# A Fourier layer's head: loads on three queues, the input's modes first, line products behind the lone modes, next weights later

## The chip, the cores and the metric

One core of a Trainium2 chip. The core has five engines with an instruction stream each: TensorE (PE; its weight loads are shown apart, as PEld), VectorE (DVE), ScalarE (ACT), GpSimd (POOL) and SyncE (SP). They meet on semaphores. The instruction streams also issue DMAs: SP and ACT on hardware queues of their own, POOL on a software queue. The metric is the time of one launch on the device, in microseconds; less is better.

## The reference, cut to what matters

A Fourier neural operator turns each of 64 images of 64x64 into 64x64 tokens; the tokens then pass an attention and a mixture of experts, which the change does not touch. The part it touches is the first of four Fourier layers.

```python
h = concat([x, grid_x, grid_y]); h = conv1x1(h, p_w, p_b)       # 3 -> 32 channels
for i in range(4):
    x_ft = rfft2(h)                                             # only 2*12*12 modes are used
    lo, hi = x_ft[:, :, :12, :12], x_ft[:, :, -12:, :12]
    out_ft = 0; out_ft[:12, :12] = lo x w_lo[i]; out_ft[-12:, :12] = hi x w_hi[i]   # per mode, 32x32 channels
    x1 = irfft2(out_ft)
    x1 = relu(conv1x1(x1, w1_w[i], w1_b[i]))
    h = h + conv1x1(x1, w2_w[i], w2_b[i])
h = conv1x1(relu(conv1x1(h, q1_w, q1_b)), q2_w, q2_b)
```

The Fourier transform is done as matmuls with cosine and sine tables. As `conv1x1` and the transform commute, the first layer's modes are those of the one-channel input, spread over channels, plus modes of the two grid channels that are known ahead.

## The kernel before

`operator_stage` (the four layers) is one program per engine; the order in it is written out by hand and engines wait on counting semaphores. The work runs in eight phases (a layer and half of the images each) of twelve chunks (`c`, one x-mode each). A chunk goes through these steps: `rs_load` (SP, L286) brings old modes into `rs`; `add_modes` (PE, L725) multiplies them by the previous layer's `w2`; `modes_add` (DVE, L567) adds them into `spec`; `mix` (PE, L739) multiplies by the chunk's spectral weights in `wch`; `mixed_evac` (ACT, L419) copies to `zc`; `out_modes` (PE, L752) multiplies by `w1`; `modes_out` (ACT, L430 to L433) copies to `zo`; `z_store` (SP, L298) writes them to DRAM, and `zt_load` (SP, L304) brings the whole phase back, turned, as `zt`. Then pairs of image rows are transformed back: `inverse_x` (PE, L773), `field_evac` (DVE, L595), `inverse_y` (PE, L784), `rectified` (ACT, L456), `modes_forward` (PE, L659), `to_q` (PE, L812) and so on; the chunks of the next phase are spread between the pairs of this one.

The spectral weights of a chunk (384 KB) come by `w_load` on POOL: one DMA of 128 rows (L387) and two of 64 (L389) into one of four buffers, once `mix` has left it. POOL then negates half of them in `negate` (L395). POOL's order is load of chunk c, then negation of chunk c-1.

Phase 0 has nothing beside it: its twelve chunks are the lone modes. Before them stands a setup:

- SP issues every load of the head: the table `tab`, the input `xin` in four DMAs (L257: 256 KB each, in pieces of 128 bytes), then 27 constants (L252). PE, DVE and POOL wait for the constants together (`const_ld` at 16 x `N_CONST`).
- PE: `x0_f`, the input's first transform (L677); the constants' products (L682 to L687) with DVE copies ahead of them (L497 to L505) and DVE masks behind them (L522 to L528); `x0_mm`, the input's second transform (L694), which needs two DVE transposes (L516) of the first; the grid product (L701), copied by DVE to `gridq` (L540). ACT copies the modes (L412), SP writes them to DRAM and reads them back by chunk.
- `line(i)` (PE, L712; 16 of them) are products of the raw input's lines, each added by DVE to `gridq` in `line_evac` (L545). Four stand before the chunks and one in each of the twelve chunks. They need nothing of the chunks, and the first `inverse_x` waits for all of them since they share PSUM banks.

Of the kernel before, what the change touches and what calls it, by code (L numbers as in the profile page):

```python
# [15 lines left out]
S = 64  # L16
C = 32
L = 4
MODES = 12
# [10 lines left out]
PAIRS = ROUNDS // 2  # L30
UNITS = 4
HALF = 6 * B
# [111 lines left out]
def operator_stage(nc, A, scratch, h_d, kept, idt):  # L144

    with ExitStack() as ctx:
# [3 lines left out]
        def sem(name):  # L150
            return ctx.enter_context(nc.semaphore(name))
# [68 lines left out]
        N_CONST = 10 + 4 + 2 + 4 * 3  # L220

        z_d, r_d, x_d = (scratch[n] for n in ("z", "r", "x"))

# [21 lines left out]
        def forward(n):  # L245

            return 0 <= n < ROUNDS * (L - 1)

        @block.sync
        def _(sp):  # L250
            def const(dst, src):
                sp.dma_start(dst, src).then_inc(const_ld, 16)  # L252

            const(tab[:, :], A["table"][:, 0:T_FG])
            for j in range(2):
                for x2 in range(2):
                    sp.dma_start(xin[64 * j:64 * j + 64, x2:S:2, :], A["xt"][64 * x2:64 * x2 + 64, :, 32 * j:32 * j + 32]  # L257
                                 ).then_inc(x_ld, 16)
            const(fg, A["table"][0:4, T_FG:T_GR].rearrange("p (i n) -> p i n", i=4))
            const(grid, A["table"][:, T_GR:T_ID])  # L260
            const(wg[:, :, :], A["w2"].rearrange("l o i -> o l i"))
            const(q1t[:, :], A["q1t"])
            const(pc[:, :], A["pc"])
            const(pg[:, :], A["pt"])
            const(b2t[:, :], A["b2t"])
            const(q1b[:, :], A["q1b"])
            const(q2c[:, :], A["q2c"])
            for i in range(4):
                const(q2b[32 * i:32 * i + 32, :], A["q2b"])
            sp.wait_ge(zeroed, 1)  # L270
            const(b1c[0:C, 0, :], A["b1t"])
            const(b1c[64:64 + C, 1, :], A["b1t"])
            for i in range(4):
                k = 32 * (i % 2)
                const(w1all[32 * i:32 * i + 32, :, k:k + 32], A["w1t"].rearrange("l i o -> i l o"))
                const(w2all[32 * i:32 * i + 32, 1:L, k:k + 32], A["w2t"].rearrange("l i o -> i l o")[:, 0:L - 1, :])
                const(w2all[32 * i:32 * i + 1, 0, k:k + 32], A["pt"][0:1, :])
            sp.wait_ge(x0_ev, 1)
            sp.dma_start(x_d, rr0).then_inc(x0_st, 16)

# [96 lines left out]
        @block.gpsimd  # L377
        def _(pool):
            g = nc.gpsimd
            g.memset(w1all[:, :, :], 0.0)  # L380
            g.memset(b1c[:, :, :], 0.0)
            g.memset(w2all[:, :, :], 0.0).then_inc(zeroed, 1)
            def w_load(c):
# [12 lines left out]

            for c in range(4):
                w_load(c)
            g.memset(rs[:, :, :], 0.0).then_inc(zeroed, 1)
            pool.wait_ge(const_ld, 16 * N_CONST)  # L400
            for c in range(4):
                negate(c)
            for c in range(4, MODES * PHASES):
                w_load(c)
                if c > 4:
                    negate(c - 1)
            negate(MODES * PHASES - 1)

        @block.scalar
        def _(act):  # L410
            act.wait_ge(x0_mm, 1)
            nc.scalar.copy(rr0.rearrange("p (j g n) -> p g j n", j=2, g=2),  # L412
                           ps[0:48, 4:6, 0:HALF].rearrange("p g (j n) -> p g j n", j=2)).then_inc(x0_ev, 1)
# [76 lines left out]
        def _(dve):  # L490
            v = nc.vector
            v.memset(ps[:, 4:6, :], 0.0).then_inc(ps_zero, 1)
            v.memset(pcs[:, 1, :], 0.0)
            dve.wait_ge(const_ld, 16 * N_CONST)

            for yh in range(2):
# [17 lines left out]
            dve.wait_ge(x0_f, 1)  # L514
            for j in range(2):
                last = v.transpose(init_modes[:, 16 * j:16 * j + 16, :].rearrange("p b c -> p (b c)"),  # L516
                                   ps[:, 6 + j, :].rearrange("p (x b) -> p b x", b=16))
            last.then_inc(x0_t, 1)

            dve.wait_ge(rep_mm, 1)  # L520
            for yh in range(2):
# [21 lines left out]
            def line_evac(i):  # L543
                dve.wait_ge(lin_mm, i + 1)
                v.tensor_tensor(qacc[:, i, :], ps[:, 4 + i % 2, :], gridq, ALU.add).then_inc(lin_ev, 1)  # L545
# [62 lines left out]
            for i in range(4):  # L608
                line_evac(i)
            for c in range(MODES):  # L610
                modes_add(c)
                line_evac(4 + c)
            field_evac(0)
            for pair in range(PAIRS * L):
                now = spectral_at(pair)
# [37 lines left out]
        def _(pe):  # L653
# [25 lines left out]
            last.then_inc(x0_f, 1)  # L679
            pe.wait_ge(rep_ok, 2)  # L680
            for i in range(2 * L):
                mm(ps[:, 0, MID * i:MID * i + MID], w2r[:, P * i:P * i + P], q1t[:, :], start=True, stop=True)  # L682
# [6 lines left out]
            pe.wait_ge(x0_t, 1)  # L689
            pe.wait_ge(ps_zero, 1)  # L690
            for ri in range(2):
                for g in range(2):
                    rows = slice(64 * g, 64 * g + 64)
                    last = mm(ps[0:64, 4 + g, 0:HALF].rearrange("p (b k) -> p b k", k=MODES), ex[ri][rows, :],  # L694
                              init_modes[rows, :, 12 * ri:12 * ri + 12], start=(ri == 0), stop=(ri == 1))
            last.then_inc(x0_mm, 1)
            pe.wait_ge(setup_ok, 1)
            pe.wait_ge(xt_ok, 1)
            for w in range(4):
# [121 lines left out]
                last.then_inc(h_mm, 1)  # L821

            pe.wait_ge(x0_ev, 1)
            for i in range(4):
# [12 lines left out]
            pe.wait_ge(lin_ev, PAIRS)  # L837
            pe.wait_ge(zo_ev, MODES)
# [930 lines left out]
```

## Time and profile before

| | |
|---|---|
| median of three runs | 1501.5 us (1500.0 to 1502.77) |
| the profiled execution | 1499.17 us |
| its span in the profile | 1497.3 us |
| busy share of the span | PE 89%, DVE 66%, ACT 43%, POOL 19% |

Times in the profile count from the start of its span. The granted clock is TensorE's, as a share of full speed. An idle stretch of an engine is given with what ended it. A DMA share above 1 means that packets overlapped on the DMA engines.

### The profile page before, as it was taken

The numbers are of one execution on the slowest core, as the hardware profiler recorded it, in microseconds if no ns is written. First come the engines' busy times: TensorE is split into PE (matmuls) and PEld (weight loads), VectorE is DVE, ScalarE is ACT, GpSimd is POOL, SyncE is SP. The second block draws the span as 40 slices with busy tenths as digits, with TensorE's granted clock in tenths as the row PEclk, the third lists the DMA queues.
The fourth block names the chain that finished last, engine by engine and source line by source line (L and its number), as shares of the span: only waits on it lengthen the run. The fifth ranks groups of instructions, "written<-read, shape, count | busy, mean of one in ns | idle before, by whom it ended". The sixth has DMA issues, their size and how long they took to land. (4 is left out here: it accounts for less than half of the span.)

```text
span 1497.3 us, 45372 instructions
## 1 busy us (share of the span) xinstructions
PE 1327.4 (89%) x20004; PEld 568.0 (38%) x20004; DVE 987.4 (66%) x1257; ACT 638.6 (43%) x840; POOL 289.1 (19%) x413
## 2 busy tenths in 40 slices
PE   2959989989889899899888838999999999999998
PEld 1514424334234244243342204554454444443332
DVE  2438798888888787987868947443752736446563
ACT  0224545445444444354455516334534435444533
POOL 3624406315135044053140012000000000000000
PEclk9969999999999899999999968999999999999999
DMA  5452545636546446456454025001001000000000
GB/s 90 137 126 86 169 91 157 174 94 167 133 131 191 99 127 178 85 154 167 106 155 88 9 59 84 2 2 30 1 2 30 2 24 8 2 2 1 15 8 22
DMA packets 113020, 119.95 MB, mean 80 GB/s; under 512 B 68024, under 2 KB 96904, under 8 KB 111546
## 3 DMA queue, kind: packets, MB, share of 16 engines
q1 hardware_dynamic: 95642, 78.59, 21.6%
q0 software_dynamic: 16096, 38.33, 10.0%
q8 instruction: 160, 2.62, 0.7%
q10 hardware_dynamic: 1088, 0.13, 0.1%
q14 instruction: 34, 0.28, 0.1%
HBM read 75.96 MB, written 35.80 MB: 75 GB/s over the span
## 5 line engine op out<-in xcount | busy, mean ns | idle before, releaser
L456 ACT ACTIVATE r<-ps 128x2048 f32<-128x2048 f32 x128 | 240.3, 1877 | 281.0 <-PE ps L784 278.1
L580 DVE STREAM_TRANSPOSE rt<-r 128x2048 f32<-128x2048 f32 x128 | 291.4, 2277 | 3.9 <-ACT r L456 2.6
L1436 ACT ACTIVATE e<-ps_tok 128x512 f32<-128x512 f32 x336 | 170.7, 615 | 217.3 <-PE ps_tok L1506 216.5
L595 DVE STREAM_TRANSPOSE field<-ps 128x1024 f32<-128x1024 f32 x128 | 157.6, 1231 | 25.5 <-PE ps L773 24.2
L784 PE MATMUL ps<-field,tab 24*64 24x512 f32 x2048 | 146.8, 628 | 20.6 <-ACT r L456 15.6
L1524 PE MATMUL ps_tok<-e,kept 128*64 128x512 f32 x672 | 160.5, 603 | 1.6 <-ACT e L1436 1.5
L1506 PE MATMUL ps_tok<-ft 64*128 64x512 f32 x672 | 159.4, 606 | 0.7 <-ACT ft L1394 0.7
L1163 DVE STREAM_TRANSPOSE turned_e<-e 128x1024 f32<-128x1024 f32 x120 | 139.0, 1213 | 16.2 <-ACT e L1436 15.8
L773 PE MATMUL ps<-zt,tab 48*64 48x192 f32 x2048 | 116.2, 343 | 30.9 <-DMA zt<-modes_scratch 14.8
L812 PE MATMUL ps<-rt,gsel 128*32 128x512 f32 x1024 | 134.5, 647 | 7.0 <-DVE qacc L589 3.2
L387 POOL DMA_DIRECT2D wch<-in_fwt x96 | 57.0, 594 | 423.6 <-PE ps L739 423.4
L395 POOL TENSOR_SCALAR wch<-wch,tab 128x384 f32<-128x384 f32 x96 | 120.1, 1251 | 73.0 <-DMA wch<-in_fwt 52.0
L550 DVE STREAM_TRANSPOSE tt<-ps 128x512 f32<-128x512 f32 x192 | 123.8, 683 | 12.2 <-PE ps L659 10.5
L659 PE MATMUL ps<-r,tab 64*32 64x512 f32 x1536 | 107.0, 611 | 14.7 <-DVE qacc L589 14.7
L1542 PE MATMUL ps_tok<-turned_e,fi 32*64 32x256 f32 x3840 | 109.1, 379 | 3.5 <-DVE turned_e L1163 3.5
L773 PEld LDWEIGHTS ps<-zt,tab 48*64 48x64 f32 x2048 | 71.2, 137 | 103.2 <-issue 49.6
L389 POOL DMA_DIRECT2D wch<-in_fwt x192 | 100.2, 527 | 4.9 <-issue 4.7
L739 PEld LDWEIGHTS ps<-kept,wch 64*64 64x64 f32 x4608 | 81.5, 136 | 50.8 <-issue 47.7
L1542 PEld LDWEIGHTS ps_tok<-turned_e,fi 32*64 32x64 f32 x3840 | 89.2, 133 | 28.8 <-DVE turned_e L1163 8.5
L419 ACT COPY zc<-ps 128x384 f32<-128x384 f32 x96 | 45.9, 478 | 120.6 <-PE ps L739 120.6
L1506 PEld LDWEIGHTS ps_tok<-ft 64*128 64x128 f32 x672 | 60.3, 186 | 95.7 <-issue 93.7
L739 PE MATMUL ps<-kept,wch 64*64 64x32 f32 x4608 | 86.2, 220 | 3.0 <-ACT zc L419 1.3
(200 smaller groups left out, 1190.9 us busy)
## 6 DMA issues: line engine op xcount, KB each, us to landing
wch<-in_fwt POOLq DMA_DIRECT2D x96, 192.0 KB, 3.0
wch<-in_fwt POOLq DMA_DIRECT2D x192, 96.0 KB, 3.4
modes_scratch<-zo SPq DMA_DIRECT2D x96, 192.0 KB, 3.4
rs<-new_modes_scratch SPq DMA_DIRECT2D x72, 192.0 KB
new_modes_scratch<-rr SPq DMA_DIRECT2D x24, 432.0 KB
zt<-modes_scratch SPq DMA_DIRECT2D x16, 576.0 KB, 8.8
fi<-kept SPq DMA_DIRECT2D x80, 64.0 KB, 2.0
zt<-modes_scratch SPq DMA_DIRECT2D x16, 288.0 KB
```

The lines of the kernel that those rows point to most:

```text
L456: nc.scalar.activation(r[:, n % 2, :, :], ps[:, 0:4, :], ACT.Relu).then_inc(r_ok, 1)
L580: v.transpose(rt[:, n % 3, :, :], r[:, n % 2, :, :]).then_inc(rt_ok, 1)
L595: v.transpose(field[:, n % 2, :, :, :, :].rearrange("p xo j n x -> p (j n) xo x"), ps[:, 4:6, :].rearrange("p j (n c) -> p (j n) c", c=32) ...
L739: last = mm(ps[64 * h:64 * h + 64, a, HB * k:HB * k + HB], wch[rows, c % 4, 64 * ky:64 * ky + 64], spec[rows, m, half, HB * ky:HB * ky + H ...
L773: last = mm(dst[:, :, :, 12 * ri:12 * ri + 12], ea[unit % 2][ri][rows, :], src, start=True, stop=True)
L784: last = mm(ps[64 * j:64 * j + 64, q, :].rearrange("p (xo n) -> p xo n", xo=8), db[rows, :], src, start=True, stop=True)
L812: last = mm(ps[32 * w:32 * w + 32, 6, :], gsel[:, 2 * l + g, :], src, start=(g == 0), stop=(g == 1))
L1163: v.transpose(turned_e[:, j, :], e[:, n % 6, :]).then_inc(te_ok, 1)
L1436: nc.scalar.activation(e[:, n % 6, 512 * h:512 * h + 512], ps[:, S_BANKS[n % 3][h], :], ACT.Exp).then_inc(exp_ok, 1)
L1506: mm(ps[:, S_BANKS[n % 3][h], :], ft[rows, j * P:j * P + P], ft[rows, i0:i0 + 512], start=True, stop=True).then_inc(s_mm, 1)
L1524: last = mm(ps[64 * h:64 * h + 64, 3, :], f[:, j, :], e[:, n % 6, 512 * h:512 * h + 512], start=(n == 0), stop=last_of)
L1542: last = mm(ps[out:out + 64, 4 + a, 0:256].rearrange("p (j r) -> p j r", r=32), fi[rows, ci % 2, b % 4, b // 4, :], turned_e[rows, :, 32 * ...
```

## The change

The constants are split in two semaphores and over three queues: SP keeps the table, half of the input and six constants; ACT issues the other half of the input and nine constants; POOL issues the twelve loads of the weights' rows, ahead of its first four `w_load`. PE's first transform and POOL's first negations now wait for the table alone.

On PE and DVE the input's second transform goes ahead of the constants' products. No line product stands ahead of the chunks; six go into every second chunk and ten stand behind the last chunk, before the wait for `zt`. PE now waits for `grid_ok` before the first chunk. POOL waits for all of phase 0's first `zt` half before it loads the weights of chunk 12 and on.

```diff
+        tab_ld, rows_ld = sem("tab_ld"), sem("rows_ld")
+        N_CONST, N_ROWS = 9 + 4 + 2, 4 * 3
...
         @block.sync
+            sp.dma_start(tab[:, :], A["table"][:, 0:T_FG]).then_inc(tab_ld, 16)
+            x_load(sp, 0)
+            const(sp, fg, ...); const(sp, grid, ...); const(sp, wg, ...)
+            const(sp, q1t, ...); const(sp, pc, ...); const(sp, pg, ...)
             sp.wait_ge(x0_ev, 1)
             sp.dma_start(x_d, rr0).then_inc(x0_st, 16)
...
         @block.gpsimd
             g.memset(w2all[:, :, :], 0.0).then_inc(zeroed, 1)
+            pool.wait_ge(zeroed, 1)
+            for i in range(4):
+                k = 32 * (i % 2)
+                for dst, src in ((w1all[...], A["w1t"]...), (w2all[...], A["w2t"]...), (w2all[...], A["pt"][0:1, :])):
+                    pool.dma_start(dst, src).then_inc(rows_ld, 16)
...
             for c in range(4):
                 w_load(c)
             g.memset(rs[:, :, :], 0.0).then_inc(zeroed, 1)
-            pool.wait_ge(const_ld, 16 * N_CONST)
+            pool.wait_ge(tab_ld, 16)
             for c in range(4):
                 negate(c)
             for c in range(4, MODES * PHASES):
+                if c == MODES:
+                    negate(c - 1)
+                    pool.wait_ge(zt_ld[0], 96)
                 w_load(c)
-                if c > 4:
+                if c > 4 and c != MODES:
                     negate(c - 1)
...
         @block.scalar
+            x_load(act, 1)
+            const(act, b2t, ...); const(act, q1b, ...); const(act, q2c, ...)
+            for i in range(4): const(act, q2b[...], A["q2b"])
+            act.wait_ge(zeroed, 1)
+            const(act, b1c[0:C, 0, :], A["b1t"]); const(act, b1c[64:64 + C, 1, :], A["b1t"])
...
         @block.vector
+            dve.wait_ge(x0_f, 1)             # the two transposes of L516, moved up from behind xt's
+            ...
             dve.wait_ge(const_ld, 16 * N_CONST)
...
-            for i in range(4):
-                line_evac(i)
             for c in range(MODES):
                 modes_add(c)
-                line_evac(4 + c)
+                if c % 2 == 0:
+                    line_evac(c // 2)
+            for i in range(MODES // 2, PAIRS):
+                line_evac(i)
...
         @block.tensor
             pe.wait_ge(x_ld, 16 * 4)
-            pe.wait_ge(const_ld, 16 * N_CONST)
+            pe.wait_ge(tab_ld, 16)
...                                          # x0_f; then x0_mm, moved up; then the constants' products
             pe.wait_ge(x0_ev, 1)
-            for i in range(4):
-                line(i)
             pe.wait_ge(zeroed, 2)
+            pe.wait_ge(rows_ld, 16 * N_ROWS)
+            pe.wait_ge(grid_ok, 1)
             for c in range(MODES + 2):
                 if c < MODES:
                     add_modes(c)
                 if 1 <= c < MODES + 1:
                     mix(c - 1)
-                if c < MODES:
-                    line(4 + c)
+                if c < MODES and c % 2 == 0:
+                    line(c // 2)
                 if c >= 2:
                     out_modes(c - 2)
+            for i in range(MODES // 2, PAIRS):
+                line(i)
             pe.wait_ge(sp_ok, MODES)
             pe.wait_ge(lin_ev, PAIRS)
```

## Rows read from the trace of the kernel before

**Rows 1.** Stretches: length, busy time of the engines, PEclk, DMA share, GB/s.
```profile
4.00:18.00 14.00, 0.00 (x0) 0.00 (x0) 0.00 (x0) 0.00 (x0) 5.06 (x9) 1.00 1.24 194
14.00:16.00 2.00, 0.00 (x0) 0.00 (x0) 0.00 (x0) 0.00 (x0) 0.00 (x0) 1.00 1.60 118
18.00:27.70 9.70, 0.00 (x0) 0.00 (x0) 0.06 (x1) 0.00 (x0) 0.00 (x0) 1.00 0.12 13
27.70:45.10 17.40, 17.35 (x126) 8.61 (x126) 11.14 (x25) 0.79 (x1) 5.38 (x4) 1.00 0.04 10
45.10:80.30 35.20, 31.89 (x964) 22.20 (x960) 15.39 (x25) 11.78 (x26) 28.06 (x41) 1.00 0.61 173
80.30:92.70 12.40, 0.00 (x0) 0.00 (x0) 0.00 (x0) 0.00 (x0) 4.74 (x7) 0.52 0.66 190
92.70:108.10 15.40, 11.81 (x112) 4.18 (x112) 7.33 (x6) 3.75 (x2) 0.00 (x0) 0.50 0.47 79
108.10:123.40 15.30, 12.69 (x220) 4.38 (x216) 14.27 (x14) 5.66 (x4) 0.00 (x0) 1.00 0.01 3
```
**Rows 2.** SP's queue in order of time: start, duration.
```profile
1.19 12.60 SPq L257 DMA_DIRECT2D r<-in_xt  x4
...
26.28 0.29 SPq L252 DMA_DIRECT2D w2all<-in_pt  x1
```
**Rows 3.** The fourth input load alone, issued at 8.63.
```profile
DMA to landing us min/median/max: 9.2/9.2/9.2
```
**Rows 4.** PE's setup in order of time: start, duration.
```profile
27.75 1.96 PE L677 MATMUL ps<-r,tab 64*32 64x512 f32 x16 [27.75 <-DMA w2all<-in_pt]
...
35.05 2.83 PE L694 MATMUL ps<-tt,tab 64*64 64x384 f32 x8
37.81 1.93 PE L701 MATMUL ps<-kept,lin 7*32 7x512 f32 x8
39.67 5.53 PE L712 MATMUL ps<-rt,lx 128*32 128x256 f32 x64
45.12 0.56 PE L725 MATMUL ps<-rs,w2all 64*64 64x192 f32 x8
```
**Rows 5.** DVE's setup in order of time.
```profile
32.94 1.26 DVE L516 STREAM_TRANSPOSE tt<-ps 128x512 f32<-128x512 f32 x2
...
35.69 0.68 DVE L528 TENSOR_TENSOR lx<-ps,tab 128x512 f32<-128x512 f32 x1
...
39.80 0.69 DVE L540 COPY rt<-ps 128x512 f32<-128x512 f32 x1 [2.68 <-PE ps L701]
```
**Rows 6.** The lone modes in order of time: first mix, a line product, last mix.
```profile
46.83 0.90 PEld L739 LDWEIGHTS ps<-kept,wch 64*64 64x64 f32 x48
...
52.41 1.07 PE L712 MATMUL ps<-rt,lx 128*32 128x256 f32 x16
...
76.92 0.90 PEld L739 LDWEIGHTS ps<-kept,wch 64*64 64x64 f32 x48
```
**Rows 7.** Groups by line and shape, POOL, 45.1 to 80.3: busy, mean ns, idle before.
```profile
L395 POOL TENSOR_SCALAR wch<-wch,tab 128x384 f32<-128x384 f32 x9 | 11.2, 1242 | 3.6 <-DMA wch<-in_fwt 3.4
...
L389 POOL DMA_DIRECT2D wch<-in_fwt x21 | 11.0, 528 | 0.0
...
L387 POOL DMA_DIRECT2D wch<-in_fwt x11 | 6.5, 592 | 15.6 <-PE ps L739 15.6
```
**Rows 8.** SP's queue behind the lone modes: last store, last piece of the first half.
```profile
80.35 1.10 SPq L298 DMA_DIRECT2D modes_scratch<-zo  x1
...
87.47 1.56 SPq L304 DMA_DIRECT2D zt<-modes_scratch  x2
```
**Rows 9.** PE at the start of the pairs, in order of time.
```profile
92.80 1.56 PE L773 MATMUL ps<-zt,tab 48*64 48x192 f32 x16 [13.05 <-DMA zt<-modes_scratch]
...
108.14 1.11 PE L784 MATMUL ps<-field,tab 24*64 24x512 f32 x16
109.19 1.09 PE L659 MATMUL ps<-r,tab 64*32 64x512 f32 x16
```

More of the change, by code:

```diff
@@ L219, in operator_stage @@
         h_st = [sem("h_st"), sem("h_st_last"), sem("h_st_act")]
-        N_CONST = 10 + 4 + 2 + 4 * 3
+        tab_ld, rows_ld = sem("tab_ld"), sem("rows_ld")
+        N_CONST, N_ROWS = 9 + 4 + 2, 4 * 3
         z_d, r_d, x_d = (scratch[n] for n in ("z", "r", "x"))
@@ L247, in forward, with const, x_load @@
             return 0 <= n < ROUNDS * (L - 1)
+        def const(eng, dst, src):
+            eng.dma_start(dst, src).then_inc(const_ld, 16)
+        def x_load(eng, j):
+            for x2 in range(2):
+                eng.dma_start(xin[64 * j:64 * j + 64, x2:S:2, :], A["xt"][64 * x2:64 * x2 + 64, :, 32 * j:32 * j + 32]
+                              ).then_inc(x_ld, 16)
         @block.sync
         def _(sp):
[L251 to L267, printed above, removed]
-            for i in range(4):
[L269 to L272, printed above, removed]
-            for i in range(4):
[L274 to L277, printed above, removed]
+            sp.dma_start(tab[:, :], A["table"][:, 0:T_FG]).then_inc(tab_ld, 16)
+            x_load(sp, 0)
+            const(sp, fg, A["table"][0:4, T_FG:T_GR].rearrange("p (i n) -> p i n", i=4))
+            const(sp, grid, A["table"][:, T_GR:T_ID])
+            const(sp, wg[:, :, :], A["w2"].rearrange("l o i -> o l i"))
+            const(sp, q1t[:, :], A["q1t"])
+            const(sp, pc[:, :], A["pc"])
+            const(sp, pg[:, :], A["pt"])
             sp.wait_ge(x0_ev, 1)
@@ L382, in _ @@
             g.memset(w2all[:, :, :], 0.0).then_inc(zeroed, 1)
+            pool.wait_ge(zeroed, 1)
+            for i in range(4):
+                k = 32 * (i % 2)
+                for dst, src in ((w1all[32 * i:32 * i + 32, :, k:k + 32], A["w1t"].rearrange("l i o -> i l o")),
+                                 (w2all[32 * i:32 * i + 32, 1:L, k:k + 32], A["w2t"].rearrange("l i o -> i l o")[:, 0:L - 1, :]),
+                                 (w2all[32 * i:32 * i + 1, 0, k:k + 32], A["pt"][0:1, :])):
+                    pool.dma_start(dst, src).then_inc(rows_ld, 16)
             def w_load(c):
@@ L410, in _ @@
         def _(act):
+            x_load(act, 1)
+            const(act, b2t[:, :], A["b2t"])
+            const(act, q1b[:, :], A["q1b"])
+            const(act, q2c[:, :], A["q2c"])
+            for i in range(4):
+                const(act, q2b[32 * i:32 * i + 32, :], A["q2b"])
+            act.wait_ge(zeroed, 1)
+            const(act, b1c[0:C, 0, :], A["b1t"])
+            const(act, b1c[64:64 + C, 1, :], A["b1t"])
             act.wait_ge(x0_mm, 1)
@@ L493, in _ @@
             v.memset(pcs[:, 1, :], 0.0)
+            dve.wait_ge(x0_f, 1)
+            for j in range(2):
+                last = v.transpose(init_modes[:, 16 * j:16 * j + 16, :].rearrange("p b c -> p (b c)"),
+                                   ps[:, 6 + j, :].rearrange("p (x b) -> p b x", b=16))
+            last.then_inc(x0_t, 1)
             dve.wait_ge(const_ld, 16 * N_CONST)
@@ L512, in _ @@
             last.then_inc(xt_ok, 1)
[L514 to L518, printed above, removed]
             dve.wait_ge(rep_mm, 1)
@@ L606, in head @@
                 v.tensor_scalar(hs[:, unit, 0:512], ps[:, 7, :], q2b[:, 0:1], None, ALU.add).then_inc(h_ev, 1)
-            for i in range(4):
-                line_evac(i)
             for c in range(MODES):
                 modes_add(c)
-                line_evac(4 + c)
+                if c % 2 == 0:
+                    line_evac(c // 2)
+            for i in range(MODES // 2, PAIRS):
+                line_evac(i)
             field_evac(0)
@@ L679, in _ @@
             last.then_inc(x0_f, 1)
+            pe.wait_ge(x0_t, 1)
+            pe.wait_ge(ps_zero, 1)
+            for ri in range(2):
+                for g in range(2):
+                    rows = slice(64 * g, 64 * g + 64)
+                    last = mm(ps[0:64, 4 + g, 0:HALF].rearrange("p (b k) -> p b k", k=MODES), ex[ri][rows, :],
+                              init_modes[rows, :, 12 * ri:12 * ri + 12], start=(ri == 0), stop=(ri == 1))
+            last.then_inc(x0_mm, 1)
             pe.wait_ge(rep_ok, 2)
@@ L688, in _ @@
             last.then_inc(rep_mm, 1)
[L689 to L696, printed above, removed]
             pe.wait_ge(setup_ok, 1)
@@ L823, in _ @@
             pe.wait_ge(x0_ev, 1)
-            for i in range(4):
-                line(i)
             pe.wait_ge(zeroed, 2)
+            pe.wait_ge(rows_ld, 16 * N_ROWS)
+            pe.wait_ge(grid_ok, 1)
             for c in range(MODES + 2):
```

## Prediction

> **What bounds the kernel now.** I first cut the span where the work changes and read the stretches [rows 1]. The change touches the first 108 us; there three stretches have PE idle or slow, and each is met by a part of the change.
>
> The first 27.7 us have no matmul. The first transform starts at 27.75, released by the last of the constants [rows 4]. Two causes lie one behind the other. From 4 to 18 us the DMA engines are more than full (share 1.24 at 194 GB/s); between 14 and 16 us, when the queue holds little but the input's 128-byte pieces, they move only 118 GB/s. From 18 to 27.7 the share is 0.12 [rows 1]: there the DMA engines wait for SP to issue. SP's queue shows it [rows 2]: the four input loads occupy it from 1.19 to 13.79, and the 27 constants behind them until 26.57, 0.47 us each. The last input load was issued at 8.63 and landed 9.2 later, at 17.8 [rows 3]; the other ten microseconds PE waits for constants that its first transform doesn't use.
>
> From 27.75 to 45.12, where the first chunk's `add_modes` starts, PE has work throughout: 17.4 us [rows 4]. Its last 5.5 are four line products that no chunk needs.
>
> The lone modes run from 45.12, PE busy 31.89 of 35.20 us [rows 1]. From the first mix at 46.83 to the last at 76.92 there are eleven chunks, 2.74 us each, of which a line product is 1.07 [rows 6].
>
> Then PE stands still: 80.3 to 92.7, 12.4 us without a matmul [rows 1], until the first half of `zt` has landed [rows 9]. SP issues the last store at 80.35 and the last piece of that half at 87.47 [rows 8]. And PE comes back at half: PEclk is 0.50 (1.2 GHz) from 92.7 to 108.1, and 1.00 behind that [rows 1].
>
> **The loads.** PE now needs the table and the input alone. That is 0.34 and 1.05 MB; the twelve row loads, 0.11 MB, go ahead of them or beside them from POOL. The first weights (1.57 MB, in before from 1.4 us on, beside the input) come behind twelve row loads on POOL, at a price that the trace doesn't show: the nearest are POOL's own weight loads, 0.53 and 0.59 us [rows 7], so about 6.7 us later. They use that time of DMA later too. Alone, the input needs 1.05 MB / 118 GB/s = 8.9 us, the table 0.34 / 194 = 1.7; from 2 us on that is 12.6, and some weights come in between: I take 13. Bounds: everything at the mean rate of 194 GB/s, 1.5 MB / 194 + 2 = 9.7; and no gain, 17.8.
>
> The Trainium skill (DMA: Bandwidth & Descriptors, section on issuing engines that are not separate queues) says that DMAs from several engines run on the same sixteen DMA engines, so spreading them saves issue time alone. The trace agrees for 18 to 27.7 us (0.12 busy, gone by the change) and, for the first 18 us, with the share of 1.24. By that rule the input would land no sooner than before; what that makes of the time is the first rival below.
>
> The issue costs: SP has six constants behind its half of the input, ACT nine, at 0.47 us: 2.8 and 4.2 us. ACT has nothing else to do until it copies the modes. So the constants land about with the input or 3 us behind it. DVE meanwhile waits for the first transform and turns it (1.96 + 1.26 us [rows 4, 5]), so up to 3.3 us of lateness cost nothing; beyond that each microsecond costs one.
>
> **The setup in its new order.** From the input's landing PE and DVE run in turn: `x0_f` 1.96, transposes 1.26, `x0_mm` 2.83, constants' products 5.34 (from 29.71, the end of `x0_f`, to 35.05), DVE's masks 1.3 (35.05 to 36.37), the grid product 1.93, its copy 0.69 [rows 4, 5], with five hand-overs of about 0.1: 15.9 us, then `add_modes` of chunk 0. Before it was 17.4. Taking the input's modes first is worth nothing in this sum by itself, since `grid_ok` at the end of the constants' chain now holds the first chunk: the modes' way over DRAM (ACT's copy, store, load) runs beside products, masks and grid. So chunk 0 starts at 13 + 15.9 = 28.9 instead of 45.1: **16.2 us** less. Weights aren't late for it: POOL's loads are out at about 15 us, and the four negations at 1.24 [rows 7] end some 8 us later.
>
> **The lone modes.** T is the start of chunk 0. PE's share of a chunk falls: every second line is gone, 2.74 - 0.54 = 2.2. But POOL has a cycle too: 0.59 + 2 x 0.53 + 1.24 = 2.89 us per chunk [rows 7], from the weights of chunk 4 on, and it starts only when the first mix frees a buffer. POOL becomes the bound: first mix ends at T + 2.7, two loads and a landing put the first negation's end near T + 8.3, seven cycles of 2.89 follow, less 1.65 since chunk 12's load no longer stands ahead of chunk 11's negation: T + 26.9, last mix at about T + 27.5. Before: 76.92 - 45.12 = T + 31.8. Against that, PE comes into the chunks colder. `x0_f` takes 1.96 us at 27.75, and the same shape takes 1.09 at 109.19 under a PEclk of 1.00 [rows 4, 9]: the setup runs at the lower level, whatever the column says there, and by 52.41 a line takes 1.07 [rows 6]; before, four dense lines stood between. I give 2.5 us for the first chunks at the lower level: last mix at T + 30. Store issue 3.43 behind it, as before (76.92 to 80.35).
>
> **Ten lines behind.** They start when PE is through, at T + 32.9, and run in the old wait: 10 x 1.07 = 10.7, and the last copy 0.8: T + 44.4 at full clock. PE has gaps at the end of the chunks, and in the 12.4 us without matmuls the clock went to 0.52 [rows 1]; for three lines at half I add 2: T + 46. `zt` would be there earlier even unhelped (T + 33.4 + 12.4 = T + 45.8). So holding back the four next weights (they come when `zt` has landed, and the first is used some 30 us behind that) is worth between nothing and the few tenths that it would be late; without lines over it, at most 7.1 us, the time from last store to last piece. Before, the first `inverse_x` stood at 92.80 = T + 47.7: **1.7 us** less, bounds 0 and 5.4 (no loss to the clock, T + 42.3).
>
> **The pairs.** PE has just run lines and comes warm to the first `inverse_x`. Before, 92.80 to 108.14 took 15.3 us with 11.81 of matmul at half [rows 1, 9]; at 1.09 / 1.96 of that it is 6.6, up to 5.2 us less where PE is what the others wait for. DVE is busy 7.33 there and takes part of it back: **4.4 us**, bounds 0 (clock down again) and 5.2.
>
> Sum: 16.2 + 1.7 + 4.4 = 22.3. The profiled execution, 1499.17 (1.9 beside its span), would come to 1476.9; it lies 2.3 under the median of 1501.5, so I predict **1479**. What lies behind follows the chain without a fixed hour, so the gain is kept.
>
> **The rivals.** *The DMA engines bind.* The input lands at 17.8, T at 33.7: gain 17.5, time 1484. For it: the share of 1.24. Against: half the bytes of that time were weights, which now come later. Chance 0.18.
>
> *All goes at full clock.* The chunks lose nothing, lines end at T + 42.3, the input lands early: 16.2 + 5.4 + 5.2, up to 3.3 more: 1471 to 1475. Chance 0.22.
>
> *Lines take the wait's place.* All ten run at half (2.14 each: T + 55) or the clock falls behind them: 16.2 - 7 + 3 or so, 1487 to 1491. For it: a stretch with PE idle brought 0.52. Chance 0.08.
>
> *Slower.* The clock is not granted from T to the lines' end: a chunk without its line is 1.67 at full clock, so 12 x 3.34 + 6 x 2.14 + 6.9 + 10 x 2.14 = 81 us against 47.7, less 16.2: 17 slower, 1518. It decides when about half of that stretch runs at the lower level (the 16.2 are used up at T + 64). Against it: PE got 1.00 back within 15.4 us of broken work [rows 1]. Chance 0.03.
>
> That the change does nothing (0.02) would need PE to wait for something else until 27 us; I see none. My forecast, 1476 to 1483, keeps 0.47. The range, 1469 to 1490, leaves out the slower end and the worst of the lines. A measurement here tells about 0.2%, 3 us, from no change. Faster 0.95, same 0.02, slower 0.03.
>
> **What would show it.** First matmul near 13 (right) or 18 (first rival); `add_modes` of chunk 0 16 behind it; POOL without idle between its loads and negations in the chunks, and mix waiting for negations; the ten lines dense up to the first `inverse_x`, and that at 0.9 and not 1.56 us. It is wrong if the constants land over 3.3 us behind the input, if POOL's row loads are much dearer than 0.6, or if PEclk is 0.50 among the chunks.

## The result, and the profile after

The changed kernel takes 1482.19 us (median of four runs, 1476.62 to 1486.91), the kernel before beside it on the same chip 1500.75 (1497.11 to 1502.77): a ratio of 0.9881, 95% interval 0.9848 to 0.9913. That is 18.6 us off the median, 1.2%; the forecast was 1479, the range 1469 to 1490. The two profiled executions, 1499.17 and 1476.62, are 22.5 apart.

I cut the changed kernel's head where its work changes, as before [rows 1], with the same columns: the stretch, its length, busy time by engine (PE, PEld, DVE, ACT, POOL), PEclk, DMA share, GB/s.

```profile
2.00:12.50 10.50, 0.00 (x0) 0.00 (x0) 0.12 (x1) 0.24 (x1) 10.50 (x20) 1.00 1.39 176
12.50:30.30 17.80, 12.20 (x62) 6.15 (x63) 9.25 (x22) 1.83 (x2) 8.50 (x10) 1.00 0.39 93
30.30:65.60 35.30, 29.01 (x864) 19.32 (x864) 10.84 (x18) 10.82 (x25) 22.85 (x32) 0.94 0.59 165
65.60:77.00 11.40, 10.61 (x164) 4.67 (x160) 6.92 (x10) 0.48 (x1) 1.48 (x3) 0.90 0.50 100
77.00:89.40 12.40, 8.84 (x118) 3.24 (x118) 6.71 (x6) 3.75 (x2) 2.66 (x5) 0.72 0.86 156
...
81.50:88.40 6.90, 5.03 (x48) 1.38 (x48) 3.58 (x3) 3.60 (x2) 0.00 (x0) 0.51 0.92 167
```

The first matmul comes at 12.5 where it came at 27.75. The chunks start at 30.3 (45.1 before) and take 35.3 us where they took 35.2, though six lines run among them instead of twelve. In place of the 12.4 us without a matmul PE is busy 10.61 of 11.40. PEclk is 0.72 in the first pairs, with a hole of 0.51 in the middle, where before it was 0.50 throughout.

The setup, PE's timeline (start, duration, instruction, in brackets the idle time ahead and what ended it), against [rows 4]:

```profile
12.54 1.96 PE L690 MATMUL ps<-r,tab 64*32 64x512 f32 x16 [12.54 <-DMA r<-in_xt]
15.98 2.83 PE L698 MATMUL ps<-tt,tab 64*64 64x384 f32 x8 [1.47 <-DVE tt L508]
20.58 3.57 PE L703 MATMUL ps<-q1t,r 32*128 32x4 f32 x16 [1.78 <-DVE pcs L523]
...
27.37 1.93 PE L714 MATMUL ps<-kept,lin 7*32 7x512 f32 x8 [1.31 <-DVE lx L540]
30.32 0.92 PE L738 MATMUL ps<-rs,w2all 64*64 64x192 f32 x8 [1.02 <-DVE rt L552]
```

The constants leave late. The loads of the input are ahead of them, and behind these the issue of ACT's first constant takes 4.61 us, that of SP's first two 5.22, where one took 0.47 on average before:

```profile
3.81 4.61 ACTq L252 DMA_DIRECT2D b2t<-in_b2t  x1
...
5.35 5.22 SPq L252 DMA_DIRECT2D kept<-in_table  x2
```

The last constant is out at 12.35. DVE, against [rows 5], waits with its first copy of constants until they land:

```profile
18.55 0.78 DVE L515 COPY r<-wg 32x512 f32<-32x512 f32 x2 [2.63 <-DMA pg<-in_pt]
```

The input is there at 12.5, as forecast; the constants are 6 us behind it, and chunk 0 comes at 30.3 and not at the forecast 28.9. The waits in the chunks from 30.3 to 65.6 (who waits, for whom; total, times, longest) and rows of the timeline tell the rest, against [rows 6, 7]:

```profile
PEld ps L752 <- POOL wch L395: 7.5, 6, 2.8
...
PE ps L752 <- POOL wch L395: 5.1, 4, 2.4
POOL wch L395 <- DMA wch<-in_fwt: 4.9, 3, 2.0
```

```profile
49.68 1.23 POOL L395 TENSOR_SCALAR wch<-wch,tab 128x384 f32<-128x384 f32 x1 [1.19 <-DMA wch<-in_fwt]
...
61.53 1.24 POOL L395 TENSOR_SCALAR wch<-wch,tab 128x384 f32<-128x384 f32 x1 [2.03 <-DMA wch<-in_fwt]
...
62.83 0.90 PE L752 MATMUL ps<-kept,wch 64*64 64x32 f32 x48 [1.81 <-POOL wch L395]
...
65.65 10.56 PE L725 MATMUL ps<-rt,lx 128*32 128x256 f32 x160
77.07 0.88 PE L786 MATMUL ps<-zt,tab 48*64 48x192 f32 x16 [0.86 <-issue]
...
83.37 2.01 PE L797 MATMUL ps<-field,tab 24*64 24x512 f32 x16 [2.13 <-ACT r L468]
...
89.37 1.11 PE L797 MATMUL ps<-field,tab 24*64 24x512 f32 x16
```

Mix waits for POOL's negations, and those in part for the weights' transfers. The ten lines are one dense row, and the first `inverse_x` comes 0.86 us behind them. SP issues the next loads at 75.25, when the first half of `zt` has landed, so `zt` was there ahead of it. That `inverse_x` takes 0.88 us and not 1.56 [rows 9]; the `inverse_y` at 83.37 is back at 2.01.

For the sum I use one late point of the head, the fifth block that ACT rectifies, at 101.74 (120.25 before). Its row for each kernel:

```profile
120.25 1.88 ACT L456 ACTIVATE r<-ps 128x2048 f32<-128x2048 f32 x1 [5.78 <-PE ps L784]
```

```profile
101.74 1.88 ACT L468 ACTIVATE r<-ps 128x2048 f32<-128x2048 f32 x1 [6.04 <-PE ps L797]
```

Chunk 0 is 14.8 earlier (45.12 to 30.32). From chunk 0 to the first `inverse_x` it takes 46.75 where it took 47.7: 0.9. From there to the fifth block 24.67 for 27.45: 2.8. The sum is 18.5, near the median's gain of 18.6. The 4 us more between the two profiled executions come from one place that the change doesn't touch, blocks 61 to 65; before's row and then that of after:

```profile
480.90:508.30 27.40, 23.62 (x280) 7.24 (x274) 19.60 (x19) 9.98 (x9) 2.04 (x3) 0.81 0.57 127
```

```profile
463.00:485.50 22.50, 19.46 (x280) 6.29 (x280) 19.49 (x19) 9.97 (x8) 2.07 (x3) 1.00 0.66 152
```

PE does the same 280 matmuls, in 27.4 us at a mean clock of 0.81 and in 22.5 at 1.00. So a total alone can't judge an edit in the head of a few us, and below "the block" means this fifth block.

### The profile page after: what moved, and what is told of

Its sections match the earlier page's. It is cut to its first block and busy times, and to the rows that moved or that the text cites. A ratio compares the mean times of both kernels' runs of the same rounds, so it can differ in the third digit from the quotient of the medians.

```text
span 1474.8 us, 45373 instructions
## 1 busy us (share of the span) xinstructions
PE 1324.1 (90%) x20004; PEld 565.9 (38%) x20004; DVE 987.7 (67%) x1257; ACT 638.2 (43%) x840; POOL 296.3 (20%) x425
## 5 line engine op out<-in xcount | busy, mean ns | idle before, releaser
L1178 DVE STREAM_TRANSPOSE turned_e<-e 128x1024 f32<-128x1024 f32 x120 | 139.0, 1213 | 16.2 <-ACT e L1451 15.8
L825 PE MATMUL ps<-rt,gsel 128*32 128x512 f32 x1024 | 130.4, 629 | 6.8 <-DVE qacc L601 3.2
```

Of the source, the lines that this page charges most:

```text
L825: last = mm(ps[32 * w:32 * w + 32, 6, :], gsel[:, 2 * l + g, :], src, start=(g == 0), stop=(g == 1))
L1178: v.transpose(turned_e[:, j, :], e[:, n % 6, :]).then_inc(te_ok, 1)
```

## The experiments

All are edits of the changed kernel, and one is that kernel again. The first five had one timed run each and are judged by one trace each; the others were timed several times beside the kernel before, and a ratio is to that kernel, with its 95% interval. T is the start of chunk 0, as in the prediction. Four executions with the same loads and the same setup (the changed kernel twice, no hold-back, negations on DVE) have T between 30.32 and 30.97, so differences of T well above 0.7 us can be read from one trace.

**Without ACT's queue.** The nine constants and half the input go back to SP; the semaphores stay split and POOL keeps its row loads.

```diff
 SP:   x_load(sp, 0)
+      x_load(sp, 1)
...
       const(sp, pg[:, :], A["pt"])
+      const(sp, b2t[:, :], A["b2t"])   # and the eight others of ACT
 ACT:
-      x_load(act, 1)
-      const(act, b2t[:, :], A["b2t"])  # and the eight others
```

> The changed kernel with ACT's share (half of the input, nine constants) issued by SP again, behind SP's own; POOL keeps the twelve row loads ahead of the weights. Theory 1 (the input came early because the weights went behind the row loads, so that the DMA engines carried it almost alone; a queue more saves issue time only): the first matmul stays at 12.5 to 13.5 us; SP issues fifteen constants at 0.47 behind the input, so they land at 18 to 20 instead of 18.5, chunk 0 starts at 30 to 32 (30.3 in the changed kernel), the time is 0 to 2 us longer. Rival (the second queue moves the input faster): the input lands near 17, chunk 0 at 34 or later, 4 us or more longer.

Measured: 1478.52 (before 1499.88 on the same chip). The first matmul starts at 12.99, the copies of the constants at 22.08, chunk 0 at 33.55, the block is at 104.69. Its PE and DVE timelines:

```profile
12.99 1.96 PE L690 MATMUL ps<-r,tab 64*32 64x512 f32 x16 [12.99 <-DMA r<-in_xt]
```

```profile
22.08 1.07 DVE L515 COPY r<-wg 32x512 f32<-32x512 f32 x2 [5.70 <-DMA b1c<-in_b1t]
```

The second queue doesn't move the input (0.45 us). With it the last constant is out at 12.35 instead of 16.5, and that is worth 3.2 us at chunk 0 and 3.0 at the block. Without it the constants land later than the 18 to 20 that I had expected, and so chunk 0 is behind the expected 30 to 32.

**One queue, weights at once.** In addition POOL's twelve row loads go to SP's end, so that the first weights start at once, as before the change.

```diff
 SP:
+      for i in range(4):   # behind the constants
+          ...              # w1all, w2all, w2all
+              sp.dma_start(dst, src).then_inc(rows_ld, 16)
 POOL:
-              pool.dma_start(dst, src).then_inc(rows_ld, 16)
```

> The changed kernel with all loads of the head on SP again, the twelve row loads last, and POOL's weights at once from 1.4 us; only what waits for what is as changed (table and input alone for the first transform, constants and rows on their own semaphores). Theory 1 (weights beside it make the input late): the input lands at 17.5 to 18 as before the change, the constants at about 21.5, chunk 0 at 33 to 34: 3 us later than the changed kernel and 11 to 12 sooner than the kernel before, so most of the 14.8 us come from what is waited for and not from the queues. Rival (the queues are what counts): chunk 0 at 38 or later.

Measured: 1486.82. The input lands at 18.9, chunk 0 starts at 35.08 (33 to 34 expected), the block is at 108.85.

```profile
18.94 1.96 PE L689 MATMUL ps<-r,tab 64*32 64x512 f32 x16 [18.94 <-DMA r<-in_xt]
```

Here the input competes with the weights again and lands even later than the 17.8 of before. Its early landing in the changed kernel is due to the weights that wait behind POOL's row loads. What is left with one queue and the old transfers, 45.12 to 35.08 at chunk 0, belongs to the split semaphore, the new order and the four lines that no longer stand ahead of chunk 0: 10.0 of the 14.8. Put back ahead of it, these lines cost 5.4 (the run with the old lines, below).

**The old order in the setup.** PE's second transform and DVE's transposes for it go back behind the constants' products.

```diff
 PE:
-      pe.wait_ge(x0_t, 1)      # ... x0_mm, ahead of the products
       pe.wait_ge(rep_ok, 2)    # ... products
+      pe.wait_ge(x0_t, 1)      # ... x0_mm
 DVE:  the two transposes into init_modes likewise, behind xt_ok
```

> The changed kernel with the constants' products ahead of the input's second transform again, on PE and DVE. The prediction's step (the order is worth nothing by itself, since the copy of the grid product holds chunk 0): chunk 0 at 30.3 to 31.6. Rival (the constants landed 6 us behind the input, and the second transform ran in that wait; put behind the products its way over ACT, the store and the load becomes the longest): chunk 0 at 33.5 to 35, the fifth rectified block (101.7 in the changed kernel) 3 to 5 us later.

Measured: 1480.7. Input and constants land as in the changed kernel (12.76, 18.32); chunk 0 starts at 33.89, 3.6 later, and the block is at 105.12, 3.4 later. The row of chunk 0:

```profile
33.89 0.92 PE L738 MATMUL ps<-rs,w2all 64*64 64x192 f32 x8 [3.18 <-DMA rs<-input_modes_scratch]
```

Chunk 0 now waits for the modes' way over DRAM. In the changed kernel this way runs while PE waits for the late constants and multiplies them.

**The old lines.** Four lines ahead of the chunks, one in each, none behind.

```diff
+      for i in range(4): line(i)
       ...
-          if c < MODES and c % 2 == 0: line(c // 2)
+          if c < MODES: line(4 + c)
       ...
-      for i in range(MODES // 2, PAIRS): line(i)
 ...      # DVE's line_evac moves likewise
```

> The changed kernel with four line products ahead of the chunks and one in each of the twelve again. Theory (POOL's cycle of 2.9 us binds the chunks, so the lines in them cost little; the four ahead cost 5.5 at the lower clock, and the first inverse product comes cold): chunk 0 at 35 to 36, last mix 29 to 31 behind it, zt landed and first inverse product at 77 to 80 at 1.56 us each, fifth rectified block at 104 to 107 against 101.7. Rival (the ten lines behind hold the first inverse product and are a loss): first inverse product before 76, fifth rectified block at 102 or sooner.

Measured: 1490.25. Chunk 0 starts at 35.68, the first `inverse_x` at 79.26 (77.07 in the changed kernel), again at 1.56 us, and the block is at 106.15: moving the lines is worth 4.4 us there.

**No hold-back.** POOL loads the next phase's weights when a buffer is free.

```diff
-                if c == MODES:
-                    negate(c - 1)
-                    pool.wait_ge(zt_ld[0], 96)
                 w_load(c)
-                if c > 4 and c != MODES:
+                if c > 4:
```

> The changed kernel with the weights of chunks 12 to 15 loaded as soon as a buffer is free. The prediction's step (the ten lines cover it): first half of zt lands 0 to 2 us later (75.25 in the changed kernel), first inverse product at 77 to 78, fifth rectified block at 101 to 103. Also one load of 1.65 us stands ahead of chunk 11's negation again, so the last mix is up to 1.7 us later. Rival (the hold is worth what the wait for zt lost to the weights): zt lands after 79, the block 3 us or more later.

Measured: 1488.96. Chunk 0 and the last mix are where they were (30.50, 63.19), but `zt` lands at 80.93 instead of 75.25, and the lines, which end at 77.9, no longer reach it. The first `inverse_x` and a window of the 27 us around it:

```profile
80.30:107.60 27.30, 22.82 (x192) 6.50 (x192) 14.32 (x11) 7.51 (x4) 0.00 (x0) 0.50 0.28 45
```

```profile
112.68 1.88 ACT L465 ACTIVATE r<-ps 128x2048 f32<-128x2048 f32 x1 [8.17 <-PE ps L794]
```

The first `inverse_x` starts at 81.05, 4.0 later and at 1.56 us; then PEclk stays at 0.50 for 27 us, and the block comes 10.9 us later. The 4.0 are the wait for `zt`. The other 6.9 go with the clock, and it isn't shown that the missing hold-back is their cause: from the first `inverse_x` to the block this kernel takes 31.63 us, but two kernels below that have the hold-back, and PE busy with lines until 0.9 us before that matmul, take 30.96 (constants first) and 29.49 (held back, negations on DVE).

**Constants first.** The two issue queues send their small constants ahead of the input; SP's two larger ones (`fg`, `grid`) stay behind it.

```diff
 SP:
-      x_load(sp, 0); const(sp, fg, ...); const(sp, grid, ...)
       const(sp, wg, ...); const(sp, q1t, ...); const(sp, pc, ...); const(sp, pg, ...)
+      x_load(sp, 0); const(sp, fg, ...); const(sp, grid, ...)
 ACT:  x_load(act, 1) behind its nine constants
```

> The changed kernel with the small constants of SP and ACT issued ahead of each one's half of the input. Theory (the constants' products waited for constants that came 6 us behind the input, and that delayed chunk 0 by about 1.5 us): constants in time for DVE at 16 us, products at 18.5 to 19, chunk 0 at 28.5 to 29, fifth rectified block at 100 to 100.5 against 101.7; time 1 to 2 us shorter, within the scatter of the runs. Rival (issuing them first delays the input by the 2 to 4 us that their issue takes): first matmul at 14.5 to 16.5, chunk 0 at 30.5 or later.

Measured: 1488.39 (1485.77 to 1490.98, four runs), ratio 0.9923 [0.9895, 0.9951]. The input lands at 21.49, chunk 0 starts at 35.18, the block is at 111.74. ACT's part of the input is now issued from 5.0 to 9.8, so that it probably runs into the first weights, which POOL issues from 8.3 on, and the input is late again, as in the kernel with one queue. Chunk 0 is 4.9 later than in the changed kernel. The block is 10.0 later, since the clock is at half for most of the way from the first `inverse_x` (80.78) to it:

```profile
82.00:106.00 24.00, 20.61 (x176) 5.62 (x176) 14.04 (x11) 7.51 (x4) 8.98 (x13) 0.52 0.61 115
```

**The negations on DVE.** Phase 0's negations of chunks 4 to 11 move from POOL (1.24 us each [rows 7]) to DVE, where one takes 0.41.

```diff
 POOL:
                 if c == MODES:
-                    negate(c - 1)
                     pool.wait_ge(zt_ld[0], 96)
                 w_load(c)
-                if c > 4 and c != MODES:
+                if c > MODES:
                     negate(c - 1)
 DVE:
                 modes_add(c)
+                if c == 4:
+                    dve.wait_ge(w_neg, 4)
+                if c >= 4:
+                    negate_here(c)   # waits w_ld, same tensor_scalar, w_neg
```

> The changed kernel with the negations of chunks 4 to 11 on VectorE, behind each chunk's modes_add; POOL only loads. Theory (POOL's 2.9 us of loads and negation is what binds the lone modes): last mix at 24 to 28 us behind chunk 0 instead of 32.5, first inverse product at 69 to 73 instead of 77.1, fifth rectified block at 94 to 98; time 4 to 7 us shorter. Rival 1 (the weights' transfer binds): last mix at 30 or more behind chunk 0, under 2 us shorter. Rival 2 (the clock falls in the gaps): PEclk at 0.5 for more than 7 us of the chunks.

Measured: 1473.87 (1471.9 to 1480.29, four runs), ratio 0.9834 [0.9795, 0.9874]. Chunk 0 starts at 30.97, the last mix at 61.35: T + 30.4 where the changed kernel has T + 32.5. The block is at 100.25, 1.5 earlier. So POOL's negations hold the chunks back, but by 2 us and not by the 4.8 that a chunk bound by POOL alone would free (seven times the cycle of 2.89 less PE's 2.2). The difference holds beyond this trace: the four kernels with negations on DVE have the last mix at T + 29.6 to T + 31.1, the eight executions with negations on POOL and the lines in the same places at T + 32.3 to T + 34.9. The first rival's number came, the last mix 30 us behind chunk 0, but not its reason, the transfers: the negations wait for them once, 0.8 us. PE itself is busy for 26.30 of the 30.38 us, and 2.40 go to a stall inside one mix, with nothing shown that ends it.

```profile
DVE wch L622 <- DMA wch<-in_fwt: 0.8, 1, 0.8
```

```profile
44.70 0.66 PE L760 MATMUL ps<-kept,wch 64*64 64x32 f32 x31
47.75 0.44 PE L760 MATMUL ps<-kept,wch 64*64 64x32 f32 x17 [2.40 <-issue]
```

**Both of these.** Constants first, and the negations on DVE.

> Both edits: small constants first, and negations of chunks 4 to 11 on VectorE. If both theories hold: chunk 0 at 28.5 to 29, first inverse product at 68 to 71, fifth rectified block at 93 to 97; time 6 to 9 us shorter than the changed kernel, 24 to 28 shorter than the kernel before. If one fails, the other's share is left.

Measured: 1488.06 (1484.97 to 1493.14, five runs), ratio 0.9925 [0.9901, 0.9948]. The input lands at 17.23, where the kernel with the same loads above had 21.49: beside the weights its landing scatters by 4 us. Chunk 0 starts at 33.15, the block is at 101.94, as in the changed kernel. The total is 6 us longer all the same: in the trace this kernel is 1.3 us behind the changed one at block 81 and 7 at block 128. I didn't find out why.

**First weights held back.** POOL issues its first four `w_load` only when input and constants have landed.

```diff
+            pool.wait_ge(x_ld, 16 * 4)
+            pool.wait_ge(const_ld, 16 * N_CONST)
             for c in range(4):
                 w_load(c)
```

> The changed kernel with POOL's first four weight loads held until the input and the fifteen constants have landed. Theory (the weights on POOL's queue are what makes the constants late: 18.5 us in the changed kernel, 6 behind the input): the constants land within 2 us of the input, their copies start at 15.5 to 16.5, chunk 0 at 27.5 to 28.5 instead of 30.3, fifth rectified block at 98.5 to 100.5 against 101.7. Rival (the loads are then too late for the negations): first mix more than 4 us behind chunk 0, block at 102 or later. Time 0 to 3 us shorter, within the scatter of the runs.

Measured: 1482.89 (1472.84 to 1487.72, seven runs), ratio 0.99 [0.9868, 0.9931]. Its DVE and PE timelines:

```profile
15.98 0.71 DVE L517 COPY r<-wg 32x512 f32<-32x512 f32 x2
```

```profile
28.91 0.92 PE L740 MATMUL ps<-rs,w2all 64*64 64x192 f32 x8 [1.32 <-DVE rt L554]
```

The constants are there when DVE is through with its transposes, 3.3 us behind the input at the most, and chunk 0 starts at 28.91. So of their 6 us of lateness in the changed kernel at least 2.7 are due to the weights that POOL sends beside them; the rest stays, as the last constant is again out only at 12.7. But the weights now come later, the last mix is at 62.40 (62.83 in the changed kernel), and the block at 101.65: nothing is gained.

**Held back, and negations on DVE.**

> First weights held as in the run before, and negations of chunks 4 to 11 on VectorE. If both small gains add: chunk 0 at 27.5 to 28.5, last mix 30 behind it, fifth rectified block at 97 to 99 against 101.7; time 3 to 5 us under the changed kernel on the same chip, about 22 under the kernel before. If the clock's state at the later phases decides, the difference is lost in 5 us of scatter.

Measured: 1476.41 (1475.28 to 1479.05, five runs), ratio 0.9856 [0.9824, 0.9888]. Chunk 0 starts at 26.24, though nothing ahead of it differs from the run before: here the first of the constants' products take 2.30 us, there 3.57. The last mix is at 56.40, the first `inverse_x` at 70.11, 7.0 us ahead of the changed kernel. At the block only 2.1 are left (99.60): from 74.0 to 94.5 the clock is at half, for the last 18 us of it with PE busy almost without a gap.

```profile
70.00:98.00 28.00, 22.80 (x228) 6.60 (x232) 17.49 (x15) 7.51 (x4) 10.21 (x15) 0.63 0.52 100
74.00:94.50 20.50, 18.18 (x152) 4.48 (x144) 12.38 (x10) 7.51 (x4) 6.98 (x9) 0.50 0.56 111
76.50:94.50 18.00, 17.76 (x144) 4.45 (x144) 11.72 (x9) 5.63 (x3) 6.98 (x9) 0.50 0.51 107
```

**The changed kernel again**, beside that one and the one above on the same chip.

> The changed kernel once more, on the same chip as the two runs before: 17 to 24 us under the kernel before, fifth rectified block between 101 and 105, as it was measured first. A block far outside would mean that the head itself scatters between executions.

Measured: 1480.21 (1475.32 to 1483.2, six runs), ratio 0.9874 [0.9842, 0.9907]. Chunk 0 at 30.54, the last mix at 62.89, the first `inverse_x` at 77.32, the block at 102.10: the head repeats to within 0.4 us. Its profiled execution took 1482.87, 6.3 more than that of the first time, of which 0.4 is there at the block, 2.8 at block 128 (847.14 for 844.32), and the rest behind.

**Fillers in PE's gaps.** The kernel held back, with negations on DVE, and PE runs eight more matmuls of the table in the wait behind the first `inverse_x` and sixteen behind the first `inverse_y`. Their results are not used.

```diff
+            def fill():
+                for q in range(4):
+                    for j in range(2):
+                        mm(ps[32 * q:32 * q + 32, 6 + j, :], d1[64 * j:64 * j + 64, :],
+                           tab[64 * j:64 * j + 64, 0:512], start=True, stop=True)
             inverse_x(0)
+            fill()
...
                 inverse_y(n)
+                if pair == 0:
+                    fill(); fill()
```

> The kernel of the run e10_hold_neg with three groups of eight matmuls on the table (one microsecond each at full clock, results unused) in PE's gaps of the first pair: one behind the first inverse_x, two behind the first inverse_y. Nothing of the result changes. Theory (the clock falls at 74 us because PE stands in those gaps, and the 20 us at the lower level give back most of the 7 us that the first inverse product gained): PEclk 1.00 through the first pairs, the fifth rectified block 22 to 24 us behind the first inverse product instead of 29.5, at 92 to 95; the time 4 to 7 us under e10's. Rival (the clock falls for another reason, or the fillers are in the way): block at 98 or later.

Measured: 1476.97 (1470.68 to 1482.53, six runs), ratio 0.9844 [0.981, 0.9878]. The first `inverse_x` starts at 73.06, chunk 0 having come at 28.75 here. The same stretch:

```profile
73.00:96.00 23.00, 19.39 (x312) 6.39 (x312) 18.43 (x17) 7.84 (x5) 10.22 (x15) 1.00 0.66 123
```

```profile
95.67 1.88 ACT L469 ACTIVATE r<-ps 128x2048 f32<-128x2048 f32 x1 [5.78 <-PE ps L807]
```

With PE's gaps filled the clock stays at 1.00, and the block is 22.6 behind the first `inverse_x`, not 29.5. It is one execution, but the only one of the fourteen profiled in which the clock doesn't fall in that stretch: the other thirteen, the kernel before among them, have it at half for 7 to 27 us there and take 24.6 to 31.6. The kernel that it is compared with was among the long ones; against the changed kernel's 24.7 the fillers are worth 2.1. The block is 6.1 us ahead of the changed kernel's in this execution. The total isn't better than without fillers: blocks 61 to 65 take 27.4 us here, with PEclk at 0.88, where the changed kernel took 22.5.

## Why the prediction was right, and where it wasn't

**The loads: right.** Input at 12.5 (13 said). The first rival, DMA engines that bind, fell: they were more than full (share 1.39), but with less in them. The run with one queue shows the reason that the prediction gave, weights behind the row loads. Without ACT's queue the input comes at 12.99 for 12.54, and all constants are there 3.5 later where their issuing ends 4.1 later. The rule that the prediction drew on (the Trainium skill, DMA: Bandwidth & Descriptors, Issuing engines are not separate DMA queues), that issuing from several engines saves only the time of issue, agrees with that. It speaks of spreading the loads alone; that the input would land no sooner, as the prediction read it, doesn't follow where the weights move too. The row loads on POOL cost what was bounded: twelve in 6.7 us, so that its weights start at 8.3 instead of 1.35.

**Constants with the input or 3 us behind: wrong by 3 us.** They landed at 18.5. The step counted 2.8 us for the issue of SP's six and 4.2 for ACT's nine. They took 7.0 and 8.4 and were out at 12.35, since the first ones were issued slowly behind the input's loads (ACT's first in 4.61; in 0.42 where it stands ahead of the input, in the kernel with constants first). The step also left out that they then travel beside the weights. Without the weights beside them (first weights held back) chunk 0 is at 28.91, and in the two other kernels with that head at 26.24 and 28.75; that the first is the forecast 28.9 is in part luck.

**The order is worth nothing: wrong.** It is worth 3.4 us. The step assumed constants in time; then `x0_mm` would only change places. With constants 6 us behind the input it fills time in which PE has nothing else, and the modes' way over DRAM is covered. The old order with constants in time wasn't run. My estimate for it, from input to chunk 0, is 15.2 us: 1.96, 5.34 and 2.83 [rows 4], and 5.0 from the end of `x0_mm` to chunk 0 in the run with the old order. The new order's terms in the prediction add up to 15.8 (it wrote 15.9), so there the step would have held.

The chunk 0 gain was put at 16.2 and measured 14.8: 10.0 for waiting for table and input alone, with the new order and without lines ahead, 1.5 for the delayed weights, 3.2 for ACT's queue. In these steps taken one by one, the order and the lines are inside the first.

**The lone modes: mis-sized.** POOL as the bound was the right mechanism, in part: with the negations on DVE the last mix is 2 us earlier. But T + 30 became T + 32.5, against T + 31.8 before, so taking lines out of the chunks gained nothing there. What the step lacked is POOL's wait for its transfers (4.9 us in three waits) and a clock at 0.50 from 50.8 to 54.2. The longest wait, 2.03 ahead of chunk 11's negation, took back the 1.65 that the step had saved there.

**Ten lines behind: right in place.** They are dense (10.56 us) and cover the landing of `zt`; first `inverse_x` at T + 46.75, T + 46 said. Put back, they cost 4.4 us. (Three lines at half cost 3.2, not the 2 that the step added, and without the 2.5 for the first chunks its bound comes to T + 41.9, not T + 42.3; neither moves the range.)

**The hold-back, "between nothing and the few tenths": wrong.** It is worth 4.0 us at the first `inverse_x`. The step put the landing of `zt` without it at T + 45.8, just ahead of the lines' end. It comes at T + 50.4, past their end at T + 47.4: the last mix was 2.7 later than T + 30, and from there to the landing it took 17.7 and not the 15.8 that the step took from the kernel before. With the hold-back that way takes 12.4. The block was 10.9 later; the other 6.9 came with a clock at half for 27 us, whose cause stays open. The size of this step never stood in the sum, since the sum had it hidden.

**The pairs: 4.4 said, 2.8 measured.** PE does come warm, but its own gaps in the first pair, 2.13 us ahead of 83.37, come with a clock at half for 7 us. That the clock falls because of such gaps is shown by filling them in the kernel with the first weights held back and negations on DVE: 29.5 us without and 22.6 with the gaps filled, and no time at half. How long it then stays at half, 7 us or 27, no run explains.

Two of the three signs that the prediction named against itself came, constants more than 3.3 us behind the input and PEclk at 0.50 among the chunks, and POOL was not, as it had expected, without idle. The total fell near the forecast all the same because the steps that were too high (1.4 at the constants, 0.8 up to the first `inverse_x`, 1.6 in the pairs) took 3.8 off 22.3; the order and the hold-back, misjudged as single edits, were in the kernel and so in the sum. That the profiled execution came to 1476.6, the 1476.9 of the sum, is chance: 4 of it lie in blocks 61 to 65. Slower, and lines in the wait's place, didn't happen; all at full clock didn't either.

Of the versions tried, the lowest ratios are those with negations on DVE: 0.9834 alone, 0.9856 with the first weights held back, 0.9844 with the fillers too. Against the changed kernel their intervals overlap (0.9824 to 0.9888 beside 0.9842 to 0.9907 on one chip), so no better version is established.

## What to carry to other kernels

When a load is late, ask what else is in the DMA engines at that time before asking which queue issues it: here moving 1.57 MB of weights out of the way gave the input 6 us, and a second queue 0.45. An edit that looks worth nothing in the sum should be costed with its neighbours late, since a hold-back or an order is worth what it covers then. Judge an edit in the head at a point just behind it, and look at the granted clock there: from the first `inverse_x` on, the same work took 22.6 us with TensorE's gaps filled and 24.6 to 31.6 without, and the total scattered by as much as the edit was worth. So a loss that comes with the clock can be put down to an edit only if other kernels without that edit don't show it too.

## What I had not expected of the hardware

- The clock fell among gaps of 1.4 and 2.1 us in TensorE's work and could stay at half for long while PE was busy: 22.82 of 27.30 us busy at 0.50 in the kernel without hold-back, 17.76 of 18.00 in the one held back with negations on DVE. Why it came back after 7 us in one kernel and 27 in another stays open.
- A mix of 48 matmuls stopped for 2.40 us in its middle, with no semaphore or engine shown. It isn't scatter: in all four kernels with negations on DVE the sixth mix stops behind its 31st matmul, for 1.85 to 2.40 us. In each an instruction load of 16 KB shows on the DMA engines at the start of the stop or up to 1.1 us ahead of it; whether it is the cause wasn't tried. In the changed kernel the sixth mix runs through in 0.90, behind a wait of 0.70 for POOL.
- The first of the setup's products ran at 3.57 us in the changed kernel and at 2.2 to 2.3 in the kernel with constants first and in the one held back with negations on DVE, all with PEclk written as 1.00.
